# Value products in two row halves, two phases behind the scores, with split VectorE units and K and V moved in eighths

## The diff under test

Each value matmul of 128 rows becomes two of 64 rows in the two row groups of the array. The first sweep over a phase's two key tiles sends the upper rows to one head's bank and the lower rows to the other head's; the second sweep swaps the banks, and the order alternates from phase to phase. The value products run two phases behind the scores and there are 8 buffers `e`. The columns of a phase are issued as scores, half of the values, scores, the other half, then feed-forward matmuls, which are spread so that phases with other work get fewer. VectorE handles a feed-forward unit in two parts: the first frees its bank; the rest is held back around a pair's start, behind the evacuation and the residual. Stores and loads of K and V go in eighths between other transfers.

```diff
 NT = 4
-NE = 4
+NE = 8
 W1R, W2R = 3, 2
 LATE = 2
 NU1, NU2 = HF // 128, D // 128
...
@@ -76,6 +76,10 @@
 
 
     at = [[] for _ in range(NPAIR * NPH)]
+    busy = [1.2 if i == 3 else 0.5 if i == 2 else 0 for _ in range(NPAIR) for i in range(NPH)]
+    for s in range(1, NS):
+        for i in (8, 9):
+            busy[s * NP * NPH + i] = 2.1
     for fs in range(NS - 1):
         work = [(fs, u, k) for u in range(NU) for k in range(last_k(u) + 1)]
         lo = (fs + 1) * NP * NPH
@@ -84,8 +88,14 @@
         else:
             parts = ((work[:-32], 26, 261), (work[-32:], 265, 282))
         for part, a, b in parts:
-            for i, x in enumerate(part):
-                at[lo + a + i * (b - a) // len(part)].append(x)
+            each = (len(part) + sum(busy[lo + a:lo + b])) / (b - a)
+            room, i = 0.0, 0
+            for g in range(lo + a, lo + b):
+                room += each - busy[g]
+                while i < len(part) and i < room - 0.001:
+                    at[g].append(part[i])
+                    i += 1
+            at[lo + b - 1] += part[i:]
     return at
 
...
@@ -126,10 +136,9 @@
     running = set()
     for n in range(NP, NPAIR):
         for i in range(NPH):
-            if i == ATT_PH:
-                take(("att", n - 1), running)
             if n % NP == 0 and i == 8:
                 take(("sum", n // NP - 1, 0), running)
+            if n % NP == 0 and i == 9:
                 take(("sum", n // NP - 1, 1), running | {banks["sum", n // NP - 1, 0]})
             for fs, u, k in FFN_AT[n * NPH + i]:
                 if (fs, u) not in AUX:
@@ -141,6 +150,8 @@
                     clock += 1
                     ended[banks[fs, u]] = clock
                     running = set()
+            if i == ATT_PH:
+                take(("att", n - 1), running)
     take(("sum", NS - 1, 0), running)
     take(("sum", NS - 1, 1), {banks["sum", NS - 1, 0]})
     for u in range(NU):
@@ -158,11 +169,7 @@
 def ffn_units_after(g):
 
 
-    i = g % NPH
-    if i in (0, 1):
-        return []
-    return [x for q in ([g - 1] if i > 2 else [g - 3, g - 2, g - 1]) for x in units_ending(q)]
-
+    return units_ending(g - 1)
 
 
...
             sp.dma_start(out=t["b2q"], in_=t["b2f"]).then_inc(S["l_c"], 16)
 
-    def store_k(p):
-
-        if p == 0:
+    def store_k(p, c):
+
...
-        sp.dma_start(out=t["Kd"][p], in_=t["kb"][p % 2]).then_inc(S[f"s_k{p % 2}"], 16)
-
-    def store_v(p):
-        sp.dma_start(out=t["Vd"][p], in_=t["vres"][p]).then_inc(S[f"s_v{p % 2}"], 16)
-
-    def load_k(n):
-
-        if n == NP:
-            for par in range(2):
-                sp.wait_ge(S[f"s_k{par}"], 16 * NP // 2)
-            sp.wait_ge(S["s_v0"], 16 * 4)
-            sp.wait_ge(S["s_v1"], 16 * 3)
-        sp.wait_ge(S["qk"], (n - 1) * NKT)
-        sp.dma_start(out=t["kb"][n % 2], in_=t["Kd"][n % NP]).then_inc(S[f"l_k{n % 2}"], 16)
-
-    def load_v(n):
-        sp.wait_ge(S["av"], (n - 1) * NPH)
-        sp.dma_start(out=t["vb"][(n + 1) % 2], in_=t["Vd"][n % NP]).then_inc(S[f"l_v{(n + 1) % 2}"], 16)
+        sp.dma_start(out=t["Kd"][p][:, part], in_=t["kb"][p % 2][:, part]).then_inc(S[f"s_k{p % 2}"], 16)
+
+    def store_v(p, c):
+        part = v_part(c)
+        sp.dma_start(out=t["Vd"][p][:, part], in_=t["vres"][p][:, part]).then_inc(S[f"s_v{p % 2}"], 16)
+
+    def v_part(c):
+        return slice(c * 8 * VC + 2 if c else 0, (c + 1) * 8 * VC + 2)
+
+    def load_k(n, c):
+
+        p = n % NP
+        if c == 0:
+            if n < 2 * NP:
+                sp.wait_ge(S[f"s_k{p % 2}"], 128 * (p // 2 + 1))
+            sp.wait_ge(S["qk"], (n - 1) * NKT)
+        part = slice(c * T // 8, (c + 1) * T // 8)
+        sp.dma_start(out=t["kb"][n % 2][:, part], in_=t["Kd"][p][:, part]).then_inc(S[f"l_k{n % 2}"], 16)
+
+    def load_v(n, c):
+        if c == 0:
+            if n == NP:
+                sp.wait_ge(S["s_v0"], 128 * 4)
+                sp.wait_ge(S["s_v1"], 128 * 3)
...
@@ -286,10 +308,12 @@
                 load_w2(s - 1, 0)
                 load_mask(s - 1, 0)
             for i in range(NPH):
-                if n + 1 < NPAIR and i == 1 and p:
-                    load_k(n + 1)
-                if n + 1 < NPAIR and i == 12:
-                    load_v(n + 1)
+                if n + 1 < NPAIR and i % 3 != 2 and i < 25:
+                    sp.wait_ge(S["qk"], n * NKT + 2 * i)
+                    if i % 3 == 1:
+                        load_k(n + 1, i // 3)
+                    elif i:
+                        load_v(n + 1, i // 3 - 1)
                 if p == 0 and i == 27:
                     load_w2(s - 1, 1)
...
@@ -499,14 +523,19 @@
             round4(x, t["xq"][:, cols], y, z).then_inc(S["xq"], 2)
         v.wait_ge(S["xq"], (s + 1) * NP)
 
-    def hidden(fs, u):
+    def hidden_first(fs, u):
+
+        a = AUX[fs, u]
+        h = t["ta"][u % 2]
+        v.wait_ge(S["ffn"], fs * NU + u + 1)
+        v.tensor_scalar(h, t["aux"][BANK[fs, u]], t["b1q"][:, u:u + 1], 0.0, ALU.add, ALU.max
+                        ).then_inc(S["auxev"], 1)
+
+    def hidden_rest(fs, u):
 
         a = AUX[fs, u]
         b = u % 2
         h, y, z = t["ta"][b], t["tb"][b], t["tc"][b]
...
             first.then_inc(S["auxev"], 1)
+
+    def output_rest(fs, u):
+
+        n = fs * NU2 + u
+        b = u % 2
+        q, y, z = t["ta"][b], t["tb"][b], t["tc"][b]
+        r = t["resid"][fs % 2][:, u * SW:(u + 1) * SW]
...
+        else:
+            output_rest(fs, u - NU1)
+
+    held = []
     for s in range(NS):
         for p in range(NP):
             n = s * NP + p
             for i in range(NPH):
+                if n and i == 2:
+                    evacuate(n - 1)
                 if s:
-                    for fs, u in ffn_units_after(n * NPH + i):
-                        if u < NU1:
-                            hidden(fs, u)
-                        else:
-                            output(fs, u - NU1)
-                if n and i == 1:
-                    evacuate(n - 1)
-                if n and i == ATT_PH + 1:
+                    for x in ffn_units_after(n * NPH + i):
+                        unit_first(*x)
+                        held.append(x)
+                    while len(held) > 1 or (held and i > 3):
+                        unit_rest(*held.pop(0))
+                if n and i == 3:
                     residual(n - 1)
                 if n < 7 and i % 4 == 0 and i:
                     keys(n * 8 + i // 4 - 1)
@@ -563,10 +608,12 @@
                     keys(n * 8 - 1)
                 if s == 0 and i in W_PHASES:
                     wpiece(p * 8 + W_PHASES.index(i))
-                if s and p == 0 and i == 9:
+                if s and p == 0 and i == 10:
                     ln2_stats(s - 1)
                 if s and p == 0 and i == 12:
                     ln2(s - 1)
+    for x in held:
+        unit_rest(*x)
     evacuate(NPAIR - 1)
     residual(NPAIR - 1)
     v.wait_ge(S["resid"], NPAIR)
@@ -626,7 +673,8 @@
         if u + 2 < NU1:
             hidden11(u + 2)
     for u in range(NU2 - LATE, NU2):
-        output(fs - 1, u)
+        output_first(fs - 1, u)
+        output_rest(fs - 1, u)
     for u in range(NU2):
         n, b = fs * NU2 + u, u % NT
...
@@ -773,25 +821,32 @@
         if i % 4 == 3:
             ins.then_inc(S["ktp"], 1)
 
-    def values(n, i, which=(0, 1)):
+    def values(n, j):
 
 
         vb = t["vres"][n] if n < 7 else t["vb"][(n + 1) % 2]
-        te.wait_ge(S["exp"], n * NKT + 2 * i + which[-1] + 1)
-        if i == 0:
-            if n >= 7:
-                te.wait_ge(S[f"l_v{(n + 1) % 2}"], 16 * ((n - 7) // 2 + 1))
-        for kt in [2 * i + w for w in which]:
+        i, second = j // 2, j % 2
+        swap = second ^ i % 2
+        if second:
+            te.wait_ge(S["swap"], n * NPH + i + 1)
+        else:
+            te.wait_ge(S["exp"], n * NKT + 2 * i + 2)
+            if i == 0:
+                if n >= 7:
+                    te.wait_ge(S[f"l_v{(n + 1) % 2}"], 128 * ((n - 7) // 2 + 1))
+                if n:
+                    te.wait_ge(S["ev_nv"], 2 * n)
+        for kt in (2 * i, 2 * i + 1):
             e = t["e"][(n * NKT + kt) % NE]
-            for h in range(2):
-                if kt == 0 and n:
-                    te.wait_ge(S["ev_nv"], 2 * (n - 1) + h + 1)
-                for q in range(4):
-                    ins = te.matmul(t["nv"][h][:, q, :], e[:, h * SW + q * 128:h * SW + (q + 1) * 128],
-                                    vb[:, 1 + kt * VC + h * HD:1 + kt * VC + (h + 1) * HD],
-                                    start=(kt == 0 and q == 0), stop=(kt == NKT - 1 and q == 3))
-        if which[-1]:
-            ins.then_inc(S["av"], 1)
+            for q in range(4):
+                for r in range(2):
+                    h = r ^ swap
+                    rows = slice(r * 64, (r + 1) * 64)
+                    ins = te.matmul(t["nv"][h][:, q, :], e[rows, h * SW + q * 128:h * SW + (q + 1) * 128],
```

(152 more changed lines are left out.)

2 lines of the change are left out of this document (removed).

## The computation

```python
x = x + attention(layernorm(x))          # 16 heads of 64; q = k = head minus its mean over tokens
    corr = softmax(einsum('bthd,bThd->bhtT', xc, xc)); out = einsum('bhtT,bThd->bthd', corr, xh)
x = x + ffn(layernorm(x))                # 1024 -> 4096 -> 1024
    h = relu(q(einsum(q43(ln), q43(w1)) + q43(b1), 5, 10))
    y = q(einsum(q43(h), q43(w2)) + q43(b2), 5, 10)
    out = where(keep, y / 0.8, 0)         # keep: fixed dropout mask; q43 rounds to 4+3 bits
```

## Where the time went without the edit

| | before |
|---|---|
| time, median of 3 runs | 2259.21 us (2257.26 to 2317.64) |
| profiled execution | 2261.43 us |
| its span on the slowest core | 2259.9 us (cores 2250.7 to 2259.9) |
| TensorE (PE) busy | 1992.3 us, 88% |
| weight loads (PEld) busy | 1079.4 us, 48% |
| ScalarE (ACT) busy | 2022.1 us, 89% |
| VectorE (DVE) busy | 1169.9 us, 52% |
| GpSimd (POOL) busy | 215.9 us, 10% |
| mean granted TensorE clock | 0.985 |
| DMA | 313.54 MB, mean 139 GB/s |

### Profiler output for the unedited kernel

How to read it: one execution, slowest core, us unless ns; L and a number is a source line. 1 busy time by engine, 2 the same in 40 slices (tenths; PEclk the granted TensorE clock), 3 DMA queues, 4 the chain that set the end, 5 groups by cost and what they waited for, 6 DMA issues and landing times.

```text
span 2259.9 us, 63800 instructions; the slowest of 8 cores (2250.7 to 2259.9 us)
## 1 busy us (share of the span) xinstructions
PE 1992.3 (88%) x23700; PEld 1079.4 (48%) x23700; DVE 1169.9 (52%) x1665; ACT 2022.1 (89%) x2253; POOL 215.9 (10%) x257
## 2 busy tenths in 40 slices
PE   1258888888889999999999999999999899999776
PEld 1235455555445555555555555555554455555333
DVE  5756777777655655111376653111654453113872
ACT  3479899999999999999999999999998899997641
POOL 3410111111100000000000000000000000000000
PEclk9999999999999999999999999999999999999888
DMA  8957555655533333233433332333333322412333
GB/s 269 319 174 225 184 180 185 178 180 183 192 122 119 119 119 109 102 133 133 146 115 104 106 114 91 133 124 108 131 126 109 112 99 102 132 58 67 112 126 112
DMA packets 62166, 313.54 MB, mean 139 GB/s; under 512 B 8112, under 2 KB 12208, under 8 KB 47536
## 3 DMA queue, kind: packets, MB, share of 16 engines
q1 hardware_dynamic: 53424, 282.16, 38.6%
q0 software_dynamic: 8448, 27.30, 3.0%
HBM read 250.45 MB, written 58.99 MB: 137 GB/s over the span
## 4 chain that ended last, share of the span: by engine, by line
ACT 42%; PE 33%; DVE 9%; issue 8%; DMA 6%; ACTq 1%; DVEq 0%; SPq 0%; POOL 0%; POOLq 0%
ACT e L683 40%; PE aux L855 11%; PE sc L754 11%; PE nv L790 10%; DMA xb<-x_tok 3%; DMA wl<-w_piece 2%; DVE st L410 1%; ACTq L682 1%; DVE tc L397 1%; ACT vall L663 1%; DVE tz L583 1%; PE aux L819 1%; DMA w1t<-w1q 1%; DVE tb L396 0%; DMA b2q<-b2f 0%
## 5 line engine op out<-in xcount | busy, mean ns | idle before, releaser
L683 ACT ACTIVATE e<-sc 128x1024 bf16<-128x1024 f32 x2048 | 1891.0, 1107 | 50.4 <-PE sc L754 44.4
L754 PE MATMUL sc<-kb 64*128 64x512 bf16 x4096 | 807.9, 383 | 88.8 <-ACT e L683 72.7
L790 PEld LDWEIGHTS nv<-vb,e 128*128 128x128 bf16 x12800 | 538.0, 98 | 285.9 <-issue 202.8
L790 PE MATMUL nv<-vb,e 128*128 128x65 bf16 x12800 | 661.4, 195 | 3.8 <-DVE att L453 2.2
L754 PEld LDWEIGHTS sc<-kb 64*128 64x128 bf16 x4096 | 245.7, 93 | 364.5 <-issue 324.4
L855 PE MATMUL aux<-xq,w1t 128*128 128x512 bf16 x1024 | 356.6, 389 | 29.8 <-DVE resid L466 13.4
L855 PE MATMUL aux<-hq,w2t 128*128 128x512 bf16 x960 | 327.3, 386 | 11.1 <-DMA w2t<-w2q 9.6
L790 PE MATMUL nv<-vall,e 128*128 128x65 bf16 x3584 | 186.4, 195 | 0.3 <-DVE att L453 0.3
L508 DVE TENSOR_SCALAR ta<-aux,b1q 128x512 f32<-128x512 f32 x96 | 71.9, 749 | 218.5 <-PE aux L855 218.5
L527 DVE TENSOR_SCALAR ta<-aux,b2q 128x512 f32<-128x512 f32 x22 | 16.5, 751 | 314.6 <-PE aux L855 314.3
L855 PEld LDWEIGHTS aux<-xq,w1t 128*128 128x128 bf16 x1024 | 98.2, 97 | 151.7 <-issue 127.5
(11 more groups left out here) (98 smaller groups left out, 1198.8 us busy)
## 6 DMA issues: line engine op xcount, KB each, us to landing
vb<-Vd SPq DMA_DIRECT2D x25, 2080.5 KB, 10.4
kb<-Kd SPq DMA_DIRECT2D x24, 2048.0 KB, 9.4
xb<-x_tok SPq DMA_DIRECT2D x16, 2048.0 KB, 11.3
wl<-w_piece SPq DMA_DIRECT2D x64, 512.0 KB, 4.2
w1t<-w1q SPq DMA_DIRECT2D x128, 256.0 KB, 3.1
w2t<-w2q SPq DMA_DIRECT2D x32, 1024.0 KB, 5.4
Kd<-kb SPq DMA_DIRECT2D x8, 2048.0 KB, 10.6
Vd<-vall SPq DMA_DIRECT2D x7, 2080.5 KB, 16.7
```

What stands on the lines that cost most here:

```text
L683: a.activation(t["e"][k % NE], t["sc"][k % 2], AF.Exp, bias=t["shift"], scale=1.0).then_inc(S["exp"], 1)
L754: ins = te.matmul(t["sc"][k % 2][:, h * SW:(h + 1) * SW], kb[rows, kt * 128:(kt + 1) * 128], kb[rows, s * SW:(s + 1) * SW], start=True, st ...
L790: ins = te.matmul(t["nv"][h][:, q, :], e[:, h * SW + q * 128:h * SW + (q + 1) * 128], vb[:, 1 + kt * VC + h * HD:1 + kt * VC + (h + 1) * H ...
```

## A guess before measuring

The prediction took ScalarE, with its 2048 exponentials, to bound the stretch that changes. Its sum was 2259 - 30 (pair-head stalls) - 10 (fewer row changes) = 2219 us, with a range of 2170 to 2292 us.

## On the chip

The kernel now needs 2.3% more time.

The change made the kernel slower: 2311.99 us (median of 4 runs, 2304.5 to 2357.16) against 2258.24 us before. The ratio is 1.023, with a 95% interval of 1.0192 to 1.0268: slower, clear of noise, though the interval does not settle whether by over 2%. The profiled execution took 2314.82 us, its span on the slowest core is 2313.3 us (cores 2286.1 to 2313.3), the mean granted clock 0.975 to 0.986, and the core with the lowest clock is the slowest. In stages 1 to 3 TensorE works 768 to each product, less those left for the end.)

The account below looks back on a forecast made before the run.

Parts of the forecast that it names:

- ScalarE bounds the stretch: Stretch that changes: ScalarE's exponentials bound it; at most about 50 us of idle time and 21 us of stretched pace winnable.
- The eight pairs of half matmuls: Value matmuls of each key tile: pairs run concurrently behind hidden loads, so they cost what eight full ones did.
- The stalls at pair heads: Start of each pair: the VectorE unit yields after its first operation, evacuation no longer waits behind a whole unit; saves 30 us.
- Fewer changes between 64 and 128 rows: TensorE's matmul order: changing less often between 64-row and 128-row matmuls may return 10 of the 21 us.
- The other side: Value matmuls, stages 1 to 3: half loads don't overlap, plus 60 us less the 30, 2290 us; no separate chance given.

## Looking back

### Why the prediction was wrong

The prediction was 2219 us, in a range of 2170 to 2292 us, and the kernel took 2311.99 us against 2258.24 us before. The main cause is that TensorE runs out of instructions. Value matmuls in row halves raise its matmuls from 23700 to 40084 and the packets that bring its instructions, 16384 bytes or 256 instructions each, from 204 to 332. In the stage without feed-forward work, where other transfers keep the DMA engines busy (a share of 0.57), they arrive too late: TensorE stood still inside blocks of matmuls 19 to 26 times on each core, and the granted clock fell to half 99 times on the 8 cores there instead of 12. With the value matmuls put back to 128 rows, and all else as changed, the kernel took 2250.61 us: the row halves alone cost 61 us, 42 us of them in that first stage.

Point by point:

- *ScalarE bounds the stretch, and at most 50 us of its idle time and 21 us of its pace can be won.* Right for the kernel before. After the change its idle time before exponentials is 82.3 us instead of 50.4 us, because TensorE now stands still itself and delivers scores late.
- *The eight pairs of half matmuls cost what eight full ones did.* Right as a matter of TensorE's array: both take 0.41 to 0.42 us a tile. This was the step that failed all the same, since the sum took it for the whole price: "16 weight loads and 16 matmuls to each key tile instead of 8" was priced by their time in the engine, and the price of bringing them there was left out. That term measured +61 us. Behind it stand pauses inside value blocks of about 37 us on each core (28 us in stage 0, 9 us in the three stages after it), none of which is left with 128-row values, and the stretches at half clock. How the 61 us divide between the two was not measured.
- *The stalls at pair heads give 30 us.* In total about right, but partly by luck. With row halves and the new feed-forward place undone the kernel took 2225.36 us, 34 us less than before, and this also holds the eighths and the new spread. Where it was won is seen in the kernel with 128-row values and the new feed-forward place: what the exponentials of the first 12 tiles of each pair take above a pace of 904 ns fell from 46 to 27 us, 17 us of these 19 in stage 3. Another 12 us were won behind the last exponential (182.8 to 171.2 us), which the prediction held to stay as it was, and 6 us in stage 0.
- *Fewer changes between 64 and 128 rows give 10 us.* There are fewer, two in a phase instead of four, and each costs about 0.1 us. But the gain was not seen, as the order that saves them has a price of its own, which the sum left out: it moves all feed-forward matmuls of a phase into its second half, which then takes 1.11 us against 0.73 us for the first, with only two score buffers between TensorE and ScalarE. With 128-row values, where no change is saved, the old place is 25 us faster (2225.36 us against 2250.61 us). With row halves the old place is 25 us slower (2337.03 us against 2311.99 us), since it brings the two changes back. So the order costs with one tiling and pays with the other.
- *The other side: half loads don't overlap, 2290 us.* It had the right instruction count in view and nearly the right time, but by luck. The trace contradicts its reason, since the loads overlap, and its own figures give another time: over 0.2 us more to a tile with 0.05 us to spare is 0.15 us, which over the 1536 tiles of stages 1 to 3 is 230 us and not 60 us.
- *The transfers in eighths* were not priced. Whole transfers in the changed kernel give 2355.94 us, so they save 44 us there and are no part of the loss.

Written as steps from kernel to kernel the outcome is 2259 us, less 34 us for all that is left when both are undone, plus 25 us for the feed-forward place, plus 61 us for the row halves: 2311 us. This adds up by construction and is no check. Taken in the other order the row halves cost 112 us and the new place gives 25 us back.

That the count of instructions does it, and not the row groups, was shown by cutting 128-row value matmuls by columns instead: no row group and no sweep wait, but 328 packets, and 137 pauses of 0.4 us or more in stage 0 came back, where the uncut matmuls have 8, and stage 0 took 517.4 us instead of 475.1 us, part of which can be that the cut matmuls take longer in TensorE. That other transfers delay the packets was shown in part: with 62 of the 64 weight pieces not loaded the pauses fell from 180 to 80 and that stage from 516.8 to 493.7 us. The transfers alone don't do it: with 128-row values the DMA share was 0.63 and no value block was interrupted for 0.4 us. That a pause sets the clock back was not tried by itself; it rests on the order, pause first and fall right after it (89 of 99 here, 78 of 91 with the matmuls cut by columns), while the kernel before had 12 falls there without one.

### What to carry to other kernels

Cutting a matmul in two may be free in the array and still cost instructions: divide the packets of the instruction queue by the time of the stage (here one packet of 256 instructions in 6 to 7 us instead of 10 us), and look for "issue" waits inside blocks of equal matmuls, above all where other transfers run. When one edit changes both how matmuls are tiled and where they stand, test the two in all combinations: here the same line was worth 25 us with one tiling and cost 25 us with the other. Where an engine is fed through two buffers, look at the longer half of a phase, and not only at its sum.

### What the runs showed of the hardware that was not expected

- TensorE can starve: with a packet of 256 instructions used up in 6 to 7 us the next one often landed too late in stage 0, at a DMA share of 0.57, and TensorE resumed 1.42 us (median) after the landing. With 10 us to a packet it hardly happened: 3 such pauses of 0.4 us or more on 8 cores before the change, against 172 after it, both in stage 0.
- 89 of the 99 stretches at a granted clock of 0.50 in stage 0 begin right after a pause of TensorE; in them a pair of score matmuls lasts 0.61 us instead of 0.39.
- A value matmul of 33 columns and its weight load take 25 ns from start to start, one of 65 columns 29 ns, and a pair of 64-row halves 29 ns together.
- In this kernel a change between matmuls of 64 and of 128 rows costs about 0.1 us: 0.32 to 0.33 us from one group's start to the next one's, instead of 0.22 to 0.23 us.
